# Both ends of the attention in a four-layer graph network: the maximum norm without GpSimd, and thirds of the next pass's tiles between the last batches

## What was changed

On one side, the maximum over the partitions is taken by a transpose on PE into one row of PSUM and a DVE reduction of that row; only partition 0 of umax is then compared. PE waits for it before it writes the same bank again. POOL has no all-reduce. Its order becomes: normalise 2, two mask biases, normalise 3, unit rows, two mask biases, then normalises and low parts with the weights of super block 1 and its mask biases between them. ACT rounds chunks 4 to 7 of x in super block 0, at batches 1, 3, 5 and 7, and no longer between the first exponents.

On the other side, `tile` is cut into three calls of `tile_part`, and from batch 6 of the last super block PE does a third of a tile between turning batch k and summing batch k - 1: ten thirds, tiles 0 to 2 and the first third of tile 3. ACT and DVE split tiles 0 to 3 in halves of 1024 columns, from batch 1 and batch 3 on. `high_after_sums` starts at batch 3. The kept tiles are 8, 24, 40, 56; the first four ring tiles are loaded as soon as the masks of each row are done. `turn_sums` of the last super block stands after tile 4, `o_rows` after DVE's tile 4.

```diff
@@ -44,7 +44,7 @@
     SPLIT_ONCE = (16, NB + 3, NB + 6, NB + 9)
-    KEPT = tuple(range(0, TILES, 16))
+    KEPT = tuple(range(8, TILES, 16))
     CH = 1024
@@ -61,7 +61,10 @@
     UNIT_AT, X1_AT = (13, 15, 18, 20), (25, 27)
-    X2_LOW_AT = {4: 4, 5: 6, 6: 12, 7: 13}
+    X2_LOW_AT = {4: 5, 5: 7, 6: 12, 7: 13}
+    EARLY_TILES, FILL_FROM = 4, 6
+    EARLY_HIGH = {1: (0, 0), 2: (0, 1), 4: (1, 0), 6: (1, 1), 8: (2, 0), 9: (2, 1), 12: (3, 0), 13: (3, 1)}
+    EARLY_LOW = {3: (0, 0), 4: (0, 1), 8: (1, 0), 9: (1, 1), 10: (2, 0), 12: (2, 1), 14: (3, 0)}
     X1_BY_ACT, X2_BY_POOL = 2, 6
@@ -349,12 +353,12 @@
+            for r in range(2):
+                sp.wait_ge(m_ready, masks_of_row(NSB - 1, r))
+                for at in first_after_rows[2 * r:2 * r + 2]:
+                    load_tile(*at)
             sp.wait_ge(s_ready, NB * NCH)
-            load_kept(0)
-            sp.wait_ge(m_ready, NB * NCH)
-            for at in first_after_rows:
-                load_tile(*at)
-            for t in KEPT[1:]:
+            for t in KEPT:
                 load_kept(t)
@@ -414,12 +418,10 @@
             pool.wait_ge(tile_used, 4 * TILES)
-            for h in range(2):
-                normalise(1, X1_BY_ACT + h)
-                for r in range(2 - h):
-                    mask_bias(r, h, 2 * h + r + 1)
-            pool.wait_ge(umax_ready, 1)
-            pool.partition_all_reduce(umax[:, 1:2], umax[:, 0:1], D, RMAX).then_inc(umax_all, 1)
+            normalise(1, X1_BY_ACT)
+            mask_bias(0, 0, 1)
+            mask_bias(1, 0, 2)
+            normalise(1, X1_BY_ACT + 1)
             pool.wait_ge(rstd_ready, 2)
@@ -427,17 +429,29 @@
             ins.then_inc(unit_by_pool, 1)
+            mask_bias(0, 1, 3)
             mask_bias(1, 1, 4)
...
             pool.wait_ge(unit_by_act, HBK + 1)
-            for c in range(X1_BY_ACT, BK):
+            normalise(1, HBK)
+            low_of_x(4, X1_BY_ACT)
+            pool.wait_ge(unitL_ready, BK)
+            stage_unit(1, 0)
+            normalise(1, HBK + 1)
+            low_of_x(4, X1_BY_ACT + 1)
+            stage_unit(1, 1)
+            for h in range(2):
+                mask_bias(0, h, 5 + h)
+            normalise(1, HBK + 2)
+            normalise(1, HBK + 3)
+            for c in range(HBK, BK):
                 low_of_x(4, c)
-                if c + 2 < BK:
-                    normalise(1, c + 2)
-
-            pool.wait_ge(unitL_ready, BK)
-            for sbi in range(1, NSB):
+                if c == HBK + 1:
+                    for h in range(2):
+                        mask_bias(1, h, 7 + h)
+
+            for sbi in range(2, NSB):
                 for r in range(2):
@@ -465,7 +479,10 @@
                     act.wait_ge(aL_ready, splits_with[before])
-                nc.scalar.activation(a_tiles(q, t)[0], a_source(q, t), ACT.Copy).then_inc(aH_ready, 1)
+                cols = slice(0, HALF) if part is None else slice(part * CH, (part + 1) * CH)
+                ins = nc.scalar.activation(a_tiles(q, t)[0][:, cols], a_source(q, t)[:, cols], ACT.Copy)
+                if part != 0:
+                    ins.then_inc(aH_ready, 1)
@@ -626,18 +643,19 @@
                         degrees((nxt + 1) * 2, (k - 9) // 2)
+                    if not before and k < 2 * HBK and k % 2 == 1:
+                        high_of_x(1, HBK + k // 2)
                     if more == 1 and k == 2:
                         root(2, 0, EARLY_LN)
-                    if more == 0 and k in (8, 10):
-                        split_high(4, (k - 8) // 2)
-                    if more == 0 and k >= 5 and k % 2 == 1:
-                        high_after_sums((k - 5) // 2)
+                    if more == 0 and k in EARLY_HIGH:
+                        t, part = EARLY_HIGH[k]
+                        split_high(4, t, part)
+                    if more == 0 and k >= 3 and k % 2 == 1 and (k - 3) // 2 < X2_BY_POOL:
+                        high_after_sums((k - 3) // 2)
...
                     exponent(r, r, c)
-                    if r == 0:
-                        high_of_x(1, HBK + c)
                     if r == 1 and c >= 2:
@@ -711,9 +729,9 @@
-            for t in range(2, TILES):
+            for t in range(EARLY_TILES, TILES):
                 split_high(4, t)
-                if t == 5:
+                if t == 6:
                     root(3, EARLY_LN, NB)
@@ -910,8 +931,10 @@
                 ins.then_inc(unit_by_dve, 1)
+            dve.wait_ge(umaxT_done, 1)
+            dve.tensor_reduce(umax[0:1, 1:2], ps[0:1, O_BANK, 0:D], AX.X, ALU.max).then_inc(umax_all, 1)
             dve.wait_ge(umax_all, 1)
-            link(dve.tensor_scalar(flag[:], umax[:, 1:2], PRODUCT_SAFE, None, ALU.is_gt))
+            link(dve.tensor_scalar(flag[0:1, :], umax[0:1, 1:2], PRODUCT_SAFE, None, ALU.is_gt))
             small_norms = dve.value_load(flag[0:1, 0:1], min_val=0, max_val=1)
@@ -991,8 +1014,9 @@
                             scale_step(i, 2, BK + EARLY_LN, 0, EARLY_LN)
-                    if more == 0 and k in (9, 12):
-                        split_low(4, (k - 9) // 3)
+                    if more == 0 and k in EARLY_LOW:
+                        t, part = EARLY_LOW[k]
+                        split_low(4, t, part)
@@ -1065,15 +1089,16 @@
-            for t in range(2, TILES):
+            split_low(4, EARLY_TILES - 1, 1)
+            for t in range(EARLY_TILES, TILES):
                 split_low(4, t)
-                if t == 2:
+                if t == 4:
                     o_rows(NSB - 1)
-                if t == 3:
+                if t == 5:
                     o_stats(NSB - 1)
...
                         scale_step(i, 3, BK + NB, EARLY_LN, NB)
-                if t == 5:
+                if t == 6:
                     for i in range(3, SCALE_STEPS):
@@ -1131,31 +1156,38 @@
         def _(pe):
-            def tile(q, t):
+            def tile_part(q, t, part):
...
                 cols = [slice(j * BANK, (j + 1) * BANK) for j in range(HBK)]
...
+                if part == 0:
+                    if h == 0 and k % BPB == 0:
+                        pe.wait_ge(yL_ready, split * BK + k // BPB + 1)
+                    if k == 0 and q >= 1:
+                        banks_free(q, h)
+                    if (q, t) in splits_with:
+                        pe.wait_ge(aH_ready, splits_with[q, t])
+                    for b, c in zip(banks, cols):
+                        pe.matmul(b, block(yH, k), high[:, c], start=(k == 0), stop=False)
+                elif part == 1:
+                    for b, c in zip(banks, cols):
+                        ins = pe.matmul(b, block(yL, k), high[:, c], start=False, stop=False)
+                    ins.then_inc(aH_used, 1)
+                else:
+                    if (q, t) in splits_with:
+                        pe.wait_ge(aL_ready, splits_with[q, t])
+                    for b, c in zip(banks, cols):
+                        ins = pe.matmul(b, block(yH, k), low[:, c], start=False, stop=(k == NB - 1))
+                        if k == NB - 1 and c.stop < HALF:
+                            ins.then_inc(bank_done, 1)
+                    ins.then_inc(tile_used, 1)
+
+            def tile(q, t):
+                for part in range(3):
+                    tile_part(q, t, part)
@@ -1268,6 +1300,8 @@
                         scores(sbi + 2, k - NBATCH + LEAD)
+                    if more == 0 and k >= FILL_FROM:
+                        tile_part(4, *divmod(k - FILL_FROM, 3))
                     if k >= 1:
@@ -1279,12 +1313,14 @@
             pe.wait_ge(t_ready, BK)
+            pe.transpose(ps[0:1, O_BANK, 0:D], umax[:, 0:1], ident).then_inc(umaxT_done, 1)
             pe.transpose(ps[0:NB, OT_BANK, 0:D], unorm[:], ident).then_inc(unormT_done, 1)
...
             pe.wait_ge(unit_by_pool, 1)
+            pe.wait_ge(umax_all, 1)
             unit_turn(HBK + 2)
@@ -1378,9 +1414,11 @@
-            for t in range(TILES):
+            for part in range(1, 3):
+                tile_part(4, EARLY_TILES - 1, part)
+            for t in range(EARLY_TILES, TILES):
                 tile(4, t)
-                if t == 1:
+                if t == 4:
                     turn_sums(NSB - 1, False)
```

More of the change, by code:

```diff
@@ L453, in _, with split_high @@
         def _(act):
-            def split_high(q, t):
+            def split_high(q, t, part=None):
                 if (q, t) not in splits_with:
@@ L763, in link, with split_low @@
                 dve.wait_ge(dve_step, chain[0])
-            def split_low(q, t):
+            def split_low(q, t, part=None):
                 if (q, t) not in splits_with:
@@ L774, in split_low @@
                 dve.wait_ge(aH_ready, splits_with[q, t])
-                dve.tensor_tensor(low, a_source(q, t), high.bitcast(F32), ALU.subtract).then_inc(aL_ready, 1)
+                cols = slice(0, HALF) if part is None else slice(part * CH, (part + 1) * CH)
+                ins = dve.tensor_tensor(low[:, cols], a_source(q, t)[:, cols], high.bitcast(F32)[:, cols], ALU.subtract)
```

(11 more changed lines are left out.)

10 lines of the change are left out of this document (1 added, 9 removed).

## The computation

```
x = LN(x + L0(x)):  twice  adj @ (f * (adj @ (x @ W))), relu between
x = LN(x + L1(x)):  cos = beta * (x @ x.T) / (|x_i| |x_j| + 1e-7)
                    P = softmax(cos + (1 - adj) * -1e9);  P @ x
x = LN(x + L2(x)):  adj @ x, a linear layer, relu, a GRU cell
x = LN(x + L3(x)):  x @ W_self + (adj @ x / deg) @ W_neigh,  deg = row sums of adj
```

## The kernel as it stood

| | us |
|---|---|
| median of 3 runs | 1746.17 (1743.38 to 1747.38) |
| the profiled execution, device time | 1748.61 |
| its span, first to last instruction | 1746.8 |
| PE busy | 1658.6 (95%) |
| DVE busy | 1376.0 (79%) |
| ACT busy | 1236.9 (71%) |
| POOL busy | 234.3 (13%) |
| mean granted clock of PE | 0.983 of full speed |

### Profiler output for the unedited kernel

One profiled execution on the slowest core, in us unless ns is written; L12 is line 12 of the kernel. 1 busy time (PEld: TensorE's weight loads), 2 busy tenths in 40 slices (PEclk: granted clock), 3 DMA queues, 4 the chain that ended last, 5 costly groups with the idle time before them and its releaser, 6 DMA issues.

```text
span 1746.8 us, 22234 instructions
## 1 busy us (share of the span) xinstructions
PE 1658.6 (95%) x8529; PEld 1376.8 (79%) x8529; DVE 1376.0 (79%) x1513; ACT 1236.9 (71%) x1247; POOL 234.3 (13%) x259
## 2 busy tenths in 40 slices
PE   7999999999999999946999999999989999999996
PEld 6787787878888887735999999999878866767885
DVE  6888887778878887754787787878768878787897
ACT  6777667666767766746778777878758767777675
POOL 0000000000000000147333333333440000000000
PEclk9999999999999999968999999999999999999998
DMA  9999999899989997933333333333359967758895
GB/s 391 364 358 370 357 341 367 288 360 359 354 303 373 364 375 271 337 130 151 145 145 136 130 134 137 142 145 146 131 207 350 352 209 240 283 192 290 320 334 189
DMA packets 63136, 461.61 MB, mean 264 GB/s; under 512 B 6672, under 2 KB 10928, under 8 KB 11312
## 3 DMA queue, kind: packets, MB, share of 16 engines
q1 hardware_dynamic: 63024, 460.14, 71.6%
HBM read 458.00 MB, written 2.11 MB: 263 GB/s over the span
## 4 chain that ended last, share of the span: by engine, by line
PE 70%; DVE 11%; DMA 9%; ACT 6%; issue 3%; POOL 1%; DVEq 0%; ACTq 0%; SPq 0%; POOLq 0%
PE ps L1155 14%; PE ps L1148 13%; PE ps L1150 13%; DMA raw<-adjT 9%; DVE aL L775 6%; PE ps L1234 6%; ACT aH L468 5%; PE ps L1249 3%; PE ps L1251 3%; PE ps L1250 3%; PE ps L1219 3%; PE ps L1221 3%; PE ps L1220 3%; DVE ptL L953 1%; PE ps L1322 1%
## 5 line engine op out<-in xcount | busy, mean ns | idle before, releaser
L775 DVE TENSOR_TENSOR aL<-raw,aH 128x2048 fp32r<-128x2048 f32 x360 | 823.3, 2291 | 191.9 <-ACT aH L468 186.2
L468 ACT ACTIVATE aH<-raw 128x2048 fp32r<-128x2048 f32 x360 | 689.3, 1918 | 276.2 <-PE ps L1150 144.1
L1148 PE MATMUL ps<-aH,yH 128*128 128x512 f32 x1472 | 409.0, 400 | 13.8 <-ACT aH L468 13.4
L1155 PE MATMUL ps<-aL,yH 128*128 128x512 f32 x1472 | 400.9, 394 | 12.4 <-DVE aL L775 12.0
L1150 PE MATMUL ps<-aH,yL 128*128 128x512 f32 x1472 | 395.3, 391 | 0.0
L1155 PEld LDWEIGHTS ps<-aL,yH 128*128 128x128 f32 x1472 | 272.2, 188 | 87.9 <-DVE aL L775 33.6
L1148 PEld LDWEIGHTS ps<-aH,yH 128*128 128x128 f32 x1472 | 271.3, 189 | 80.5 <-issue 20.7
L1150 PEld LDWEIGHTS ps<-aH,yL 128*128 128x128 f32 x1472 | 277.2, 188 | 59.1
L953 DVE TENSOR_TENSOR ptL<-ps,ptH 128x512 fp32r<-128x512 f32 x256 | 176.5, 690 | 89.3 <-ACT ptH L600 87.0
L600 ACT ACTIVATE ptH<-ps 128x512 fp32r<-128x512 f32 x192 | 114.3, 595 | 85.3 <-PE ps L1234 79.3
L410 POOL TENSOR_SCALAR raw<-raw 128x2048 f32<-128x2048 f32 x64 | 122.4, 1912 | 270.8 <-ACT raw L514 270.5
(11 more groups left out here) (144 smaller groups left out, 1676.7 us busy)
## 6 DMA issues: line engine op xcount, KB each, us to landing
raw<-adjT SPq DMA_DIRECT2D x364, 1024.0 KB, 6.4
raw<-adj SPq DMA_DIRECT2D x30, 2048.0 KB, 8.0
raw<-adj SPq DMA_DIRECT2D x4, 1024.0 KB, 6.7
kept<-adjT SPq DMA_DIRECT2D x4, 1024.0 KB, 16.7
xT<-norms SPq DMA_DIRECT2D x1, 2048.0 KB, 6.6
out<-xrow SPq DMA_DIRECT2D x8, 256.0 KB, 4.7
xrow<-x_rows SPq DMA_DIRECT2D x1, 1024.0 KB, 14.6
xrow<-x_rows SPq DMA_DIRECT2D x1, 768.0 KB, 8.9
```

What stands on the lines that cost most here:

```text
L468: nc.scalar.activation(a_tiles(q, t)[0], a_source(q, t), ACT.Copy).then_inc(aH_ready, 1)
L775: dve.tensor_tensor(low, a_source(q, t), high.bitcast(F32), ALU.subtract).then_inc(aL_ready, 1)
L1148: pe.matmul(b, block(yH, k), high[:, c], start=(k == 0), stop=False)
L1155: ins = pe.matmul(b, block(yH, k), low[:, c], start=False, stop=(k == NB - 1))
```

## Timing with the edit

New time over old: 0.9851, so faster.

The changed kernel takes **1719.03 us** (median of 4 runs, 1712.72 to 1721.44) beside 1745.45 (4 runs, 1743.38 to 1747.38) for the kernel before: ratio 0.9851, 95% interval 0.9827 to 0.9875. The forecast was 1719.3, range 1713 to 1727.5.

A forecast was written before the change was run, and what follows sets the result against it. TensorE, busy 95% of the span, bounds the kernel and idles at both ends of the attention. Start 22.3 plus end 4.6 gives 26.9 off the profiled 1748.61: 1721.7, less 2.4 to the median, 1719.3 us; range 1713 to 1727.5.

The forecast's parts named there:

- The all-reduce: Start of attention: POOL's program changes, 5.8 and 7.65 us, and the 0.38 between go with the operation.
- Rival B: Start: DVE's eight unit-row operations take turns with POOL's four, 3.1 us more; gain 23.8, 1722.4 us; chance 0.10.
- The chain that is late next: Super block 1's start: row load, degrees, mask bias, mask chunk; PE idles about 7 us, next score product at 787.75.
- rival C: Start: row load takes 10 us and POOL keeps degrees waiting 3.1 more; gain 20.8, 1725.4 us; chance 0.10.
- The clock term: Super block 0, after PE's 7 us idle: half of 4 us lost at half clock, minus 2.0 us.
- Super blocks: POOL's new order in super block 0 makes row 1's mask bias late, costing 0.3 us; super blocks stay at 30.2.
- rival D: All 14 super blocks: POOL's lateness is never caught up, PE waits in each; slower, 1754 us at 32.7 each; chance 0.03.
- The end: Last super block and first tiles of pass 4: 8.5 us gained, 1.1 and 2.8 given back, 4.6 net.
- DVE's at 3 and 4 put 0.4 us onto batch 6: Last super block: DVE's early half splits at batches 3 and 4 delay batch 6 by 0.4 us.
- Rival A: The end gives nothing: DVE's queue passes on late halves, POOL's normalises stretch; gain 22.3, 1723.9 us; chance 0.13.
- The waits behind it: PE's waits at tiles 4, 4, 5 and 6 behind the last super block: 0.7, 0.4, 1.7 and 1.3 us.
- the start: Start of attention through super block 0: 24.6 us at super block 1's fifth score pair, less 2.0 and 0.3, 22.3.

The follow-up runs named there:

- swap_only: Kernel before with only the all-reduce replaced by PE's transpose and DVE's reduce, old orders and old end: 1729.11 us, ratio 0.9941.
- halves: Changed kernel with super block 1's adjacency rows loaded in 1 MB halves, degrees between the exponents and POOL's mask biases earlier: 1715.85 us, ratio 0.9853.
- halves2: halves with ScalarE's exponents of the two rows in pairs, the rest spread over batches 1 to 5, degrees and mask biases moved to fit: 1709.32 us, ratio 0.9816.
- start_only: The changed kernel's whole start with the end of the kernel before: 1718.57 us, ratio 0.9873 against the kernel before.
- light_pool: Changed kernel with POOL's last normalises and low parts for pass 4 cut to 8 columns, same order of operations: 1711.53 us (one run).
- low_later: Changed kernel with DVE's two low halves of tile 0 moved from batches 3 and 4 to 4 and 6: 1713.53 us, ratio 0.9831.
- after: The changed kernel itself, first measurement and profile: 1719.03 us, ratio 0.9851 against the kernel before.
- after_again: The changed kernel unchanged, measured and profiled a second time: 1718.53 us, ratio 0.9864 against the kernel before.
- turn_early: Changed kernel with PE's transposes of the last super block's sums ahead of tile 4 instead of behind it: 1713.53 us, ratio 0.9828.
- combo: halves2, turn_early and low_later in one kernel: 1708.26 us, ratio 0.9802 against the kernel before.

## Looking back

### Why the forecast held, and which terms were mis-sized

**The all-reduce** was the first term, and it was right with its two program changes: swap_only's 13.1 us against 5.8 + 0.38 + 7.65 = 13.8 in the earlier trace rows. It shows that both idle times go with the operation; that POOL changes its program in them is inferred, no row names it. What PE and DVE do in its place hides beside the unit rows, as worked out.

**Rival B** (DVE and POOL take turns over the unit rows, 3.1 us) didn't come. The forecast's reason against it said too much: that `tensor_scalar` doesn't wait for POOL is wrong, beside a mask bias it waits 1.7 us. It was right for the case that it was used on, since POOL's operation in the row at 756.76 is of the kind of its unit rows.

**The chain that is late next** (row load, degrees, mask bias, mask chunk) came out to 0.4 us. In it ScalarE's seven exponents end at 771.10 and the degrees begin at 771.12, so the row, issued at 762.91, had landed within 8.2 us and rival C's late row didn't come. halves and halves2 say what this wait consists of: bringing load, degrees and mask biases forward gave 0.7 to 1.1 us, the order on ScalarE and POOL, with the clock that it keeps up, 4.8 more. The clock term was under-sized: 2.0 forecast, 2.6 measured.

**Super blocks**: rival D had its place and a small price. Laid beside the kernel before, score product by score product, the gain falls from 22.4 to 21.7 us within 10 us of batch 3, still in super block 0: by 0.2 where ScalarE rounds batch 4 late, and by 0.46 where DVE's first mask chunk of row 1 waits 1.50 us for POOL's late mask bias and the ptL behind it comes late. PE's idle time there is only 0.19 us in the timeline, yet its next sum starts 0.36 later than in its usual rhythm and the step from one score product to the next takes 2.30 us instead of 1.84. The forecast had 0.3 for this. In all later super blocks together the gain shrinks by 0.3 more, 0.14 of it at one place in the twelfth; no wait shows it, and its cause stays open.

**The end was over-sized**: 4.6 forecast, 2.9 measured against the kernel before (24.3 - 21.4), of which 1.2 is the clock's fall in the kernel before; 1.4 to 1.8 on top of start_only. The step that failed is "DVE's at 3 and 4 put 0.4 us onto batch 6": the half was taken at 1.14 us, but it started 0.04 us after POOL's low part and took 2.33, and PE waited 1.43. Rival A had named the milder half of it, POOL's normalises stretched by DVE's splits; they were (5.05 us for four), and nothing waited for them. That a split waits for a low part stood in none of the rivals. light_pool and low_later, by two ways, show it to be the cause. The waits behind it were sized right (0.1 to 0.25 us off each). At tile 8, 2.6 us of the 26.9 are missing: 0.9 in the start (the fifth pair 0.4 better than forecast, the clock 0.6 worse, the super blocks 0.7 worse) and 1.7 in the end, 1.1 of it at batch 6 (1.5 instead of 0.4). Passes 0 to 3 scatter by more than that, so that the median came within 0.3 us of the forecast is in part luck: the rest of the span is 23.6 to 25.1 us shorter, not 26.9, and the later comparison of medians gives 22.6.

### What to carry to other kernels

Before an order is filled further, look at what each new operation starts beside: an fp32 split on DVE costs double when it starts with POOL's low part, and right behind that low part, beside POOL's normalises, it doesn't. When a stall is taken away, read what stands in the in-order queue of the engine that is late next: here it held back work that PE needed behind work that it needed four batches later. And take the difference of two profiles from a point after the part that both share.

### What the hardware showed unexpectedly

- **Passes 0 to 3, the same code in all kernels, end anywhere from 738.2 to 749.0 us** in fourteen profiled executions. ScalarE's waits for loads of adjT up to 738 us are 103.6 us before and 54.1 after; in the first 100 us the DMA moved 377 and 389 GB/s. From pass 3 on, the two profiled executions of the changed kernel agree within 0.4 us at tile 8 and within 1.4 at the end of the span. The medians of a kernel's runs carry the scatter of passes 0 to 3, the differences from the end of pass 3 don't.
- With the same code up to there, PE works at half clock behind the 7 us wait for 5.6 us in after, 5.5 in after_again and turn_early, 6.2 in low_later and 3.3 in light_pool. A difference at tile 8 of under about 1 us can be this alone, so the small effects of the end are better read from the last super block on.
- A DVE operation on 16 columns (`tensor_copy`, or `tensor_scalar` with a constant) that starts beside POOL's mask bias ends with it: 1.88 us instead of 0.17. Unit rows with scalars from memory beside POOL's took 0.29 us each instead of 0.27, and a 16-column `tensor_scalar` with constants beside a normalise 0.32 instead of 0.18.
- DVE's split of 1024 columns took 1.21 to 1.22 us alone. Started 0.04 us after POOL's low part it took 2.32 to 2.34, 0.1 us after it 2.24 to 2.27, 0.6 us after it 1.76 to 1.81. Started beside a normalise it took 1.21 to 1.25 in all kernels but for one of 1.34 in low_later and 1.33 in combo, and the normalises took 5.05 us for four where 3.13 is usual. So who gives way depends on POOL's operation: DVE for a low part that has begun, POOL in a normalise.
